# The last layer's experts: the down product of one and the up product of another, in turns of one tile

### Which function is being tuned?

```python
def _L1_ffn_ref(x, W1, b1, W2, b2, gate_w, gate_b, temperature):
    TOP_K = 2
    gates = (jnp.einsum('bsd,de->bse', x, gate_w) + gate_b) / temperature
    weights, indices = jax.lax.top_k(gates, TOP_K)
    weights = jax.nn.softmax(weights, axis=-1)
    h = jnp.einsum('bsd,edf->bsef', x, W1) + b1           # up: 256 -> 1024
    h = jax.nn.gelu(h, approximate=False)
    all_out = jnp.einsum('bsef,efd->bsed', h, W2) + b2    # down: 1024 -> 256
    expert_out = jnp.take_along_axis(all_out, indices[..., None], axis=2)
    return jnp.sum(expert_out * weights[..., None], axis=2)
```

### Which lines change?

The up product is cut into its 8 blocks. Where the kernel before ran the 8 tiles of a down product and then the 8 blocks of the up product two experts on, the kernel after runs one tile of the down product, one block of the up product, and so on, eight times. The number of matmuls, their shapes, operands and banks are the same. The signal `f_y` of a down product now comes after seven of the up blocks. The bias product of expert 0 stands behind the joint stretch. Experts 6 and 7 have no up product beside their down product.

```diff
-                def f_up(e):
-                    use(f"e1_{e}")
-                    for f in range(FT):
-                        if e >= 2 and f % 4 == 0:
-                            pe.wait_ge(s("f_hid"), 2 * (e - 2) + f // 4 + 1)
-                        ins = by_features(2 + 2 * (e % 2) + f // 4, (f % 4) * T, f"e1_{e}", f * P, INNER)
-                        if f % 4 == 3:
-                            ins.then_inc(s("f_h"), 1)
+                def f_up(e, f):
+                    if f == 0:
+                        use(f"e1_{e}")
+                    if e >= 2 and f % 4 == 0:
+                        pe.wait_ge(s("f_hid"), 2 * (e - 2) + f // 4 + 1)
+                    ins = by_features(2 + 2 * (e % 2) + f // 4, (f % 4) * T, f"e1_{e}", f * P, INNER)
+                    if f % 4 == 3:
+                        ins.then_inc(s("f_h"), 1)
 
                 def f_down(e):
                     pe.wait_ge(s("f_hid"), 2 * e + 2)
                     if e >= 2:
                         pe.wait_ge(s("f_y_used"), e - 1)
-                    by_tokens(ps[6 + e % 2][0:T, 0:D], hT[:, e % 2], f"e2_{e}").then_inc(s("f_y"), 1)
+                    use(f"e2_{e}")
+                    for f in range(FT):
+                        ins = mm(ps[6 + e % 2][0:T, 0:D], hT[:, e % 2, f, :], w(f"e2_{e}", f * D, D), f == 0, f == FT - 1)
+                        if f == FT - 1:
+                            ins.then_inc(s("f_y"), 1)
+                        if e + 2 < E1:
+                            f_up(e + 2, f)
 
                 pe.wait_ge(s("x_copied"), 2)
-                f_up(0)
-                f_up(1)
+                for e in range(2):
+                    for f in range(FT):
+                        f_up(e, f)
...
                     if e == 0:
                         pe.wait_ge(s("f_shareT"), 1)
                         mm(ps[0][0:T, 0:D], shareT[:, :], eb2[:, :], True, True).then_inc(s("f_bias"), 1)
-                    if e + 2 < E1:
-                        f_up(e + 2)
```

### What does the profiler show before the change?

One profiled execution on the slowest core, in us unless ns is written; L12 is line 12 of the kernel. 1 busy time (PEld: TensorE's weight loads), 2 busy tenths in 40 slices (PEclk: granted clock), 3 DMA queues, 4 the chain that ended last, 5 costly groups with the idle time before them and its releaser, 6 DMA issues.

```text
span 221.4 us, 4872 instructions; the slowest of 8 cores (216.4 to 221.4 us)
## 1 busy us (share of the span) xinstructions
PE 211.1 (95%) x2065; PEld 180.1 (81%) x2065; DVE 102.6 (46%) x271; ACT 89.0 (40%) x217; POOL 10.6 (5%) x19
## 2 busy tenths in 40 slices
PE   6699799999999999999899999998999999999994
PEld 6696678885988888888698998887889888888883
DVE  3339999869514067857464343674171100000000
ACT  3115888443313651003301437765339123332230
POOL 6000033000000000000600000000000000000000
PEclk9999999999999999999995899999999999999999
DMA  5999999935305764557960098400055278799200
GB/s 116 308 321 336 287 317 354 330 99 209 99 0 189 273 204 145 189 192 238 326 198 0 12 324 243 188 0 3 0 189 192 93 296 337 262 300 340 90 0 21
DMA packets 7301, 42.19 MB, mean 191 GB/s; under 512 B 936, under 2 KB 1536, under 8 KB 2928
## 3 DMA queue, kind: packets, MB, share of 16 engines
q1 hardware_dynamic: 6992, 41.41, 55.9%
q10 hardware_dynamic: 288, 0.48, 0.8%
HBM read 41.77 MB, written 0.11 MB: 189 GB/s over the span
## 4 chain that ended last, share of the span: by engine, by line
PE 83%; DVE 9%; DMA 3%; ACT 3%; issue 1%; SPq 0%; DVEq 0%
PE bank L172 68%; DMA ring<-w_qk 3%; PE bank L174 3%; PE bank L175 3%; PE bank L176 3%; DVE kz L507 2%; PE bank L1052 2%; PE bank L799 2%; DVE cT L500 1%; ACT p L397 1%; DVE split_lo L476 1%; PE bank L770 1%; PE bank L859 1%; ACT p1T L409 1%; DVE stats L439 1%
## 5 line engine op out<-in xcount | busy, mean ns | idle before, releaser
L172 PE MATMUL bank<-xT,ring 128*64 128x112 f32 x1184 | 63.9, 269 | 2.2 <-DMA ring<-w_qk 1.8
L172 PEld LDWEIGHTS bank<-xT,ring 128*64 128x64 f32 x1184 | 60.5, 143 | 6.7 <-issue 4.6
L172 PE MATMUL bank<-ring,hT 128*112 128x256 f32 x196 | 45.6, 385 | 0.0
L172 PEld LDWEIGHTS bank<-ring,hT 128*112 128x112 f32 x196 | 33.5, 177 | 8.5 <-DVEq L623 0.2
L426 ACT ACTIVATE hT<-bank,cb_sb 128x112 f32<-128x112 f32 x64 | 17.1, 367 | 28.1 <-PE bank L172 28.1
L756 DVE SCALAR_TENSOR_TENSOR X<-bank,share,X 112x256 f32<-112x256 f32 x8 | 3.9, 484 | 47.6 <-PE bank L172 47.6
L799 PE MATMUL bank<-ident 128*128 128x128 f32 x92 | 15.2, 330 | 1.6 <-POOL ident L216 1.6
L799 PEld LDWEIGHTS bank<-ident 128*128 128x128 f32 x92 | 14.5, 241 | 1.8 <-POOL ident L216 1.6
L700 DVE CUSTOM_DVE_ANT_0 p<-bank,mask_sb 112x375 f32<-112x375 f32 x16 | 8.7, 546 | 7.4 <-PE bank L172 7.0
L174 PE MATMUL bank<-split_hi,cTs_hi 128*125 128x512 f32 x24 | 10.6, 443 | 0.6 <-DVE split_lo L476 0.6
L172 PE MATMUL bank<-ring,oT 128*112 128x256 f32 x48 | 11.1, 381 | 0.0
(11 more groups left out here) (193 smaller groups left out, 277.3 us busy)
## 6 DMA issues: line engine op xcount, KB each, us to landing
ring<-w_e SPq DMA_DIRECT2D x16, 1024.0 KB, 7.1
ring<-w_gu SPq DMA_DIRECT2D x4, 1024.0 KB, 6.4
ring<-w_f SPq DMA_DIRECT2D x3, 1024.0 KB, 6.7
ring<-w_wq SPq DMA_DIRECT2D x2, 1024.0 KB, 13.0
ring<-w_w SPq DMA_DIRECT2D x2, 1024.0 KB, 18.3
ring<-w_dn SPq DMA_DIRECT2D x4, 512.0 KB, 4.5
ring<-w_qk SPq DMA_DIRECT2D x2, 512.0 KB, 8.0
ring<-w_qk SPq DMA_DIRECT2D x1, 1024.0 KB, 12.5
```

The costliest lines, as they stand in the source:

```text
L172: return nc.tensor.matmul(o, left, right, start=start, stop=stop)
```

### How fast was the old version?

| | before |
|---|---|
| runs, us | 236.22, 236.45, 223.28 (median 236.22) |
| profiled execution, its own time, us | 223.2 |
| span in the profile, slowest core, us | 221.4 |
| spans of the 8 cores, us | 216.4 to 221.4 |
| mean granted TensorE clock of the cores | 0.985 to 1.000 |
| TensorE matmuls busy, share of the span | 211.1 us, 95% |
| VectorE, ScalarE busy | 102.6 us, 89.0 us |
| DMA, mean over the span | 191 GB/s |

### Did it help?

Slower: a run takes 6.2% more time than it did.

| | before | after |
|---|---|---|
| undisturbed runs, us | 223.28, 220.95, 222.36 | 236.29, 235.70 |
| their ratio, 95% interval | | 1.062 (1.048 to 1.076) |
| median of all six runs, us | 229.75 | 245.45 |
| cores at full clock, median span, us | 217.5 (8 cores) | 231.95 (36 cores) |
| slowest core of the profiled execution, span, us | 221.4 | 234.5 |

The kernel is 6.2% slower: 14.4 us per core (231.95 - 217.5).

A forecast was written before the change was run, and what follows sets the result against it. The prediction took TensorE, running without a gap from 169.8 us to the end, as the bound. It summed 223.28 + 8.8 for added switches + 0.8 for late weights = 232.9, so 233 us, range 226 to 243 us.

The forecast's parts named there:

- What bounds the block: From 169.8 us to the end: TensorE matmuls run without a gap, VectorE and ScalarE wait; no idle TensorE time to win.
- The added switches: Between down and up passes in six experts: 42 more pairs of switches at about 0.21 us, 8.8 us.
- Late weights: An expert's second matrix is released later: a wait of 0.4 us for loads, perhaps twice, 0.8 us.
- The strongest other way: Switch price hidden where passes alternate, only loads late, by 1.85 us twice: 227.0 us; chance within 2% 0.25.
- The time: Whole kernel: 233 us, range 226 to 243 us; chance of slower by over 2% 0.70.

### Why the prediction failed on the size, and what it had right

The main cause of the measured outcome: the up products run as 64-column matmuls, two side by side, and the down products as 112-column ones over the whole array. Each change from one to the other costs TensorE 0.15 to 0.18 us. Taking turns made eight pairs of such changes per expert (one down and one up product) instead of one, over six experts 42 more at 0.336 us: 14.1 us of the 14.4 us by which the cores became slower. It was shown from four sides: with half as many turns an expert took 7.87 us instead of 9.20 (6.85 before); with up blocks of 128 columns in turns, eight turns took 6.9 us, against 7.01 when the products followed each other; with down tiles halved to 64 and 48 columns a turn fell from 1.15 to 0.82 us; and with those halves and no turns the kernel was 0.7% (0.1 to 1.3%) faster than before. The Trainium skill says it in TensorEngine Tiling (Array Packing), Tiling Modes, Key Properties: "Changing tiling mode (not just tile) drains the TensorE". These runs agree: the way there and back took 0.34 us.

Point by point:

- **What bounds the block.** The prediction said that TensorE sets the pace without a gap, that Gelu and the sums have room and keep it, and that there is no idle time to win. Right: VectorE and ScalarE waited for TensorE before and after (47.6 and 28.1 us before, 61.2 and 43.3 after).
- **The added switches.** The prediction named the right mechanism, 42 more pairs, and saw the 0.34 us delay of the weight load. It failed in the price, the mis-sized term of the sum: 0.21 us instead of 0.336, so 8.8 us instead of 14.1. The price was the small rest of a subtraction: 6.85 us for an expert, less 3.46 for the down product, less 3.18 for the 64 matmuls of the up product. The 3.18 was half the length of a group of 128 such matmuls up to its modelled end, and that end lies past the start of what follows: with no switch behind them, eight of them are 0.55 us long while the next group starts after 0.385. Taken from start to start, 64 are 3.08 us, and the same subtraction gives 0.31.
- **Late weights.** The prediction expected two waits of 0.4 us, from an expert of 8.3 us against 8.7 us to landing. Seven of 8 cores had none, as the expert became 9.2 us long, and the eighth waited 0.74 us once. The 0.8 us that the sum had for them so made up for a small part of the 5.3 us missing in the price, which was luck. The mechanism is real and showed as soon as the switches were gone: with the down tiles halved and in turns, an expert had 6.52 us, TensorE waited 4.2 us in all for weights on the profiled core, and the kernel was 4.1 us slower than before instead of 2 us faster. With 128-column up blocks an expert was about 7 us long either way, and only in turns did TensorE wait for weights.
- **The strongest other way.** The prediction's rival said that the price is paid once where long runs meet and hidden where they alternate. It is not hidden: with four turns and with eight each added pair cost the same 0.34 us.
- **The time.** The forecast was 9.6 us on top of 223.28. The two runs without a lowered clock took 235.70 and 236.29 us, within the range of 226 to 243 and 13.8 us above the 222.2 of such runs before; the direction held, and the forecast rise was 0.7 of the measured one. The median of all six runs, 245.45, lies outside. The upper end stood 10 us over the forecast, to cover the longer runs, while the runs of before already differed by 13 us; 233 plus that is 246.

### What carries over to other kernels?

Before interleaving two matmul streams, look whether their tiles divide the array in the same way; if not, make them so or keep each stream long, as every change back and forth cost 0.34 us here. Where that price is read from a profile, take it from start to start or from two numbers of turns, never from the length of a group, whose last end is modelled. And two stages made into one release their buffers together: weights that had the time of two experts to arrive then have one.

### What did the runs show of the hardware?

- A matmul of 64 columns and one of 48, into partitions 0 to 63 and 64 to 111, ran side by side: four such matmuls over 256 columns took 0.43 us from start to start, as long as two of 112 columns. The uneven split cost nothing.
- The same up product took 3.08 us as 64 matmuls of 64 columns (8 x 0.385) and 3.56 us as 32 of 128 columns (181.97 to 185.53), so the halves were the cheaper form while the division of the array stayed.
- With the down tiles halved and in turns, the granted clock fell after a pause of TensorE of 2.08 us to 0.53 in the stretch from 186 to 188 us, close to the lower of its two levels (1.2 of 2.4 GHz), and 2.0 us of work took 3.72: the wait cost 1.7 us beyond its own length. Around the wait of 1.32 us on the same core the clock stayed at 1.00 (208 to 210 us). In this kernel and the one with 128-column up blocks in turns, the cores at full clock had 40 waits for weights. None of the 34 of 1.81 us or less was followed by a lower clock, and five of the six longer ones (1.89 to 3.02 us) were. The sixth, 2.84 us long, was followed by a clock of 1.00, so the length of the pause alone did not decide it:

```profile
203.96 0.60 PE L172 MATMUL bank<-xT,ring 128*64 128x112 f32 x8 [2.84 <-DMA ring<-w_e]
...
204.00:206.00 2.00, 2.00 (x32) 1.70 (x34) 0.00 (x0) 0.00 (x0) 0.00 (x0) 1.00 0.98 283
```
